# Storing the result in two halves of 64 rows, issued by two engines

## The chip, the cores and the metric

The kernel runs on 8 cores of one Trainium2 chip, with the same program on each core and no exchange between them. The time is device time in microseconds (us) of the slowest core, from the launch to the end of the program; lower is better. A core has a matrix engine (PE), a vector engine (DVE), ScalarE (ACT), GpSimd (POOL) and SyncE (SP), each with its own stream of instructions. They meet only through semaphores. Transfers between HBM and the core's memory are run by 16 DMA engines; SP and ACT each have a queue through which they hand transfers to them.

## The reference

A layer of four parts over x of shape (2, 512, 128): an LSTM over the tokens, band attention with a layer norm on its output, a GRU, and a mixture of 8 experts of which each token uses 2:

```python
x = x + _L0_attn_ref(_L0_cond_ref(x, cond_1024, ...), ...)   # LSTM, then attention
x = x + _L0_ffn_ref(_L0_cond2_ref(cond_1024, x, ...), ...)   # GRU, then experts
# _L0_ffn_ref ends with
out = jnp.einsum('bte,betd->btd', gate_topk, expert_out)
```

## The kernel before

Each core holds one sample's 512 tokens as 4 chunks of 128 and works out the recurrences for all of them by repeated sweeps (13 for the LSTM, 16 for the GRU) that settle on the fixed point. The experts are then computed only for the core's own 128 tokens, and the result that leaves the core is one tile, `sums`, of 128 rows (tokens) by 128 columns in float32: 64 KB, 512 bytes a row.

The order of work on each engine is written out by hand, with waits on semaphores that count up. What bears on the end:

- **DVE**, `weighted_sum` (lines 924 to 949): it multiplies each expert's rows by the token's gate and adds them up in two running sums; line 947 joins them, line 949 (the helper at line 921) adds expert 7. Each step adds 1 to `sums_ready`, and the last makes it `NE + 2` = 10.
- **SP**, `store` (lines 374 to 376): it waits for `sums_ready` to reach 10 and issues the transfer of all of `sums` to `out`; a landed transfer adds 16 to `stored`. `is_stored` (line 379) waits for that 16, at the very end of SP's stream.
- **ACT**, `experts` (lines 532 to 550): its last step is `units(4)`, a ReLU (line 536). After it ACT has no more arithmetic.
- `general_path` (line 330): every engine waits for `settled_step` to reach 3 (DVE's test that the sweeps have settled), loads the flag `settled` into a register (line 335) and branches on it (line 338). For these inputs the sweeps have settled, so the branch goes past `stages`, a second version of the work that runs full sweeps.
- The block's exit (line 63): each engine drains and reports, and the last exchange of semaphores releases all five. SP's report comes behind `is_stored`.

ACT issues one transfer in this kernel, that of `small` at line 460, in its first microsecond; SP issues all others.

Of the kernel before, what the change touches and what calls it, by code (L numbers as in the profile page):

```python
# [38 lines left out]
B, T, D = 2, 512, 128  # L39
# [8 lines left out]
NE, HID = 8, 256  # L48
# [13 lines left out]
def recurrent_kernel(nc: bass.Bass, t_in, out: bass.AP):  # L62
    with ExitStack() as ctx:
        def sb(name, shape, dt=F32):
            return ctx.enter_context(nc.sbuf_tensor(name, shape, dt))
# [113 lines left out]
        sums = sb("sums", [128, D])  # L179
# [37 lines left out]
        def units_pre(lo, hi):  # L217
            bank, at = UNIT_AT[lo]
            return ps[:, bank, at * CH:(at + hi - lo) * CH]
# [27 lines left out]
        def stage_sem(name):  # L247
            stage_sems.append(sem(name))
            return stage_sems[-1]
# [11 lines left out]
        out_pre, sums_ready = stage_sem("out_pre"), stage_sem("sums_ready")  # L261
        fixed_rows_pre, own_consts, w1_cast = stage_sem("fixed_rows_pre"), sem("own_consts"), sem("w1_cast")
        stored = stage_sem("stored")
# [25 lines left out]
        def wait(eng, s, count):  # L289

            if count > 0:
                eng.wait_ge(s, count)
# [9 lines left out]
        def barrier(eng, side):  # L302
            eng.drain().then_inc(arrived, 1)
            eng.wait_ge(go[side], 1)
            eng.drain()

        def release(sp, side, sems):

            sp.wait_ge(arrived, 4)
            sp.drain()  # L310
            sp.sem_clear(arrived)
            sp.sem_clear(go[1 - side])
            for s in sems:
                sp.sem_clear(range(s[0].num, s[-1].num + 1))
            sp.drain().then_inc(go[side], 1)

        def full_sweeps(eng, sweep, peeled, at_barrier):

            for k in range(peeled):
                sweep(k, NCH)  # L320
                at_barrier(k % 2)
            with eng.Fori(0, FULL_SWEEPS // 2):
                for k in range(peeled, peeled + 2):
                    sweep(k, NCH)
                    at_barrier(k % 2)
# [4 lines left out]
        def general_path(eng, stages, skip=None, before=None):  # L330

            eng.wait_ge(settled_step, 3)
            redo, done = f"redo_{eng.engine.name}", f"done_{eng.engine.name}"
            with eng.register() as flag:
                eng.reg_load(flag, settled[0:1, 0:1])
                if before:
                    before()
                branch = eng.br_ne(flag, 0, on_true=done, on_false=redo)
                if skip:
                    branch.branch_hint(skip)  # L340
            with nc.body(redo, valid_engines=[eng.engine]):
                stages()
                eng.br(done)
            nc.switch_bb(done)
# [5 lines left out]
        @block.sync  # L350
        def _(sp):
            FFN_PIECES = FFN_LOADS // 2

            def load(dst, src, s):
                sp.dma_start(dst, src).then_inc(s, 16)

            load(wx_x[:, 0:FIRST_COLS], t_in["wx_x"][:, 0:FIRST_COLS], first_in)
            load(wx_x[:, FIRST_COLS:], t_in["wx_x"][:, FIRST_COLS:], x_in)
            sp.wait_ge(first_in, 16)
            load(wh[:, :], t_in["Wh"], wh_in)  # L360
            sp.wait_ge(wh_in, 16)
            load(rest[:, :], t_in["rest"], rest_in)
            sp.wait_ge(rest_in, 16)
            w1_in = t_in["W1"].rearrange("e d (k h) -> d e k h", k=KH)
            w2_in = t_in["W2"].rearrange("e (k p) d -> p e k d", p=128)
            for n in range(FFN_PIECES):
                part = slice(n * NE // FFN_PIECES, (n + 1) * NE // FFN_PIECES)
                load(w1[:, :, :].rearrange("p (e k) h -> p e k h", k=KH)[:, part, :, :], w1_in[:, part, :, :], ffn_in)
                sp.wait_ge(ffn_in, 16 * (2 * n + 1))
                load(w2[:, part, :, :], w2_in[:, part, :, :], ffn_in)  # L370
                sp.wait_ge(ffn_in, 16 * (2 * n + 2))
            load(b2[:, :], t_in["b2"], ffn_in)

            def store():
                sp.wait_ge(sums_ready, NE + 2)
                sp.dma_start(out, sums[:, :]).then_inc(stored, 16)

            def is_stored():
                sp.wait_ge(stored, 16)

            store()

            def stages():
                is_stored()
                release(sp, 1, [stage_sems, sweep_sems])
                full_sweeps(sp, lambda k, n: None, L_PEELED, lambda side: release(sp, side, [sweep_sems]))
                release(sp, 0, [sweep_sems])
                release(sp, 1, [sweep_sems])
                full_sweeps(sp, lambda k, n: None, G_PEELED, lambda side: release(sp, side, [sweep_sems]))
                store()  # L390

            general_path(sp, stages)
            is_stored()

        @block.gpsimd
# [63 lines left out]
        def _(act):  # L459
# [25 lines left out]
            def attention(first=0, beside=None):  # L485
                def square(j):
                    act.wait_ge(o_pre, j + 1)
                    wait(act, sq_ready, j)
                    act.activation(squares[:, :], attn(j, 0), ACT.Square,
                                   accum_out=square_sum[:, j:j + 1]).then_inc(sq_ready, 1)  # L490

                def scale(j):
                    act.wait_ge(rstd_ready, j + 1)
                    act.activation(normed[:, j, :], attn(j, 0), ACT.Copy, scale=rstd[:, j:j + 1]).then_inc(norm_step, 1)

                for j in range(first, NCH):
                    take_qkv(j)
                square(0)
                square(1)
                scale(0)  # L500
                square(2)
                square(3)
                if beside:
                    beside()
                scale(2)
# [26 lines left out]
            def experts(at, steps=0):  # L532
                def units(group):
                    lo, hi = UNIT_GROUPS[group]
                    act.wait_ge(hid_pre, group + 1)
                    act.activation(hidden[:, lo:hi, :].rearrange("p u t -> p (u t)"), units_pre(lo, hi),
                                   ACT.Relu).then_inc(hid_ready, 1)

                wait(act, g_h_ready, steps)
                act.activation(h_own[:, :], g_h[:, bass.ds(at + 1, CH)], ACT.Copy).then_inc(h_own_ready, 1)  # L540
                units(0)
                units(1)
                act.wait_ge(gate_step, 3)
                act.activation(shares[:, :], shifted[:, :], ACT.Sigmoid, bias=first_lead[:, 0:1],
                               scale=2.0).then_inc(shares_ready, 1)
                units(2)
                units(3)
                act.wait_ge(gT_pre, 1)
                act.activation(gates_T[:, :], gates_T_pre, ACT.Copy).then_inc(gT_ready, 1)
                units(4)  # L550

            def own_x2(at):

                act.wait_ge(x2_ready, NCH)
                act.activation(x2_own[:, :], x2T[:, bass.ds(at, CH)], ACT.Copy).then_inc(x2_own_ready, 1)
# [27 lines left out]
            attention(1, own_offset)  # L583
            at, = offset
            BESIDE[NCH + 3] = lambda: own_x2(at)
            skip = act.mark_branch_hint_location()
            gru(0, GRU_SWEEPS * NCH, GRU_ROUGH, beside=BESIDE)
            experts(at, GRU_SWEEPS * NCH)

            def stages():  # L590
                barrier(act, 1)
                full_sweeps(act, lstm, L_PEELED, lambda side: barrier(act, side))
                barrier(act, 0)
                attention()
                barrier(act, 1)
                own_x2(at)
                full_sweeps(act, gru, G_PEELED, lambda side: barrier(act, side))
                experts(at)

            general_path(act, stages, skip)  # L600

        @block.vector
# [851 lines left out]
```

## Time and profile before

| | |
|---|---|
| time, median of 3 runs | 132.22 us (131.89 to 132.43) |
| the profiled execution | 132.24 us |
| its span, slowest core (4) | 130.5 us |
| spans of all cores | 129.4 to 130.5 us |
| DVE busy | 118.5 us (91%) |
| PE busy | 114.1 us (87%) |
| ACT busy | 104.7 us (80%) |
| `out<-sums` | 64.0 KB, one issue, 2.7 us to landing |

The span runs from a core's first instruction to its last; the program's time is 1.7 us longer than the longest span. Busy is the time in which an engine works on data; issuing a transfer, waiting and branching don't count. Letters with a q (SPq, ACTq, PEldq) stand for an engine's sequencer, which does those things. The chain of waits follows the work that ended last back from the end.

### The profile page before, as it was taken

How to read it: one execution, taken by the hardware profiler on the slowest of the kernel's cores; microseconds unless marked ns; L12 is line 12 of the kernel's file. 1: busy time of each engine (PE TensorE's matmuls, PEld its weight loads, DVE VectorE, ACT ScalarE, POOL GpSimd, SP SyncE). 2: the span in 40 equal slices, each digit the busy share in tenths (PEclk: the TensorE clock that was granted, in tenths of full speed). 3: DMA queues.
4: the chain of work that ended last, by engine and by line, in shares of the span. 5: the costliest groups of instructions: out<-in, count | busy, mean ns of one | idle time of the engine just before them, and what ended most of it. 6: DMA issues, size and time to landing. Idle time of an engine off the chain costs nothing.

```text
span 130.5 us, 3709 instructions; the slowest of 8 cores (129.4 to 130.5 us)
## 1 busy us (share of the span) xinstructions
PE 114.1 (87%) x1149; PEld 86.2 (66%) x1149; DVE 118.5 (91%) x497; ACT 104.7 (80%) x451; POOL 8.6 (7%) x35
## 2 busy tenths in 40 slices
PE   5989999996878789999778888889989999899980
PEld 1379899893344346897554544568768999677960
DVE  3899999999999999993499999999999999999970
ACT  4379999898998987764679999999999999874700
POOL 7501000000000000043300000000000000000000
PEclk9999999999999999999999999999999999999999
DMA  2625343405300000000000000000000000000001
GB/s 54 185 58 213 86 106 88 120 24 138 101 1 0 0 5 3 0 0 5 3 0 0 0 8 0 0 3 5 3 0 0 0 5 0 5 0 0 5 5 30
DMA packets 4104, 4.10 MB, mean 31 GB/s; under 512 B 232, under 2 KB 3696, under 8 KB 4080
## 3 DMA queue, kind: packets, MB, share of 16 engines
q1 hardware_dynamic: 3936, 3.74, 10.1%
q8 instruction: 10, 0.16, 0.5%
q10 hardware_dynamic: 144, 0.08, 0.4%
q14 instruction: 14, 0.11, 0.4%
HBM read 3.76 MB, written 0.07 MB: 29 GB/s over the span
## 4 chain that ended last, share of the span: by engine, by line
DVE 35%; PE 34%; ACT 13%; issue 11%; DMA 3%; DVEq 1%; SPq 0%
PE ps L1021 33%; DVE g_new L846 5%; DVE g_rough L858 4%; DVE l_c L676 4%; DVE l_d L661 4%; DVE l_ig L654 3%; DMA wx_x<-in_wx_x 3%; ACT l_ifo L477 3%; DVE l_h L649 3%; DVE g_rh L837 2%; ACT l_tc L475 2%; DVE g_d L868 2%; ACT g_rz L525 2%; ACT g_cand L513 2%; ACT g_rz L527 2%
## 5 line engine op out<-in xcount | busy, mean ns | idle before, releaser
L477 ACT ACTIVATE l_ifo<-ps 128x384 f32<-128x384 f32 (+1 forms) x52 | 25.0, 480 | 0.0
L470 ACT ACTIVATE l_g<-ps 128x128 f32<-128x128 f32 (+1 forms) x52 | 14.4, 276 | 6.0 <-PE ps L1021 3.7
L676 DVE TENSOR_TENSOR_SCAN l_c<-l_ifo,l_c,l_ig 128x128 f32<-128x128 f32 (+1 forms) x39 | 18.5, 473 | 0.2
L525 ACT ACTIVATE g_rz<-ps 128x128 f32<-128x128 f32 (+1 forms) x60 | 16.9, 282 | 1.7 <-PE ps L1021 1.0
L513 ACT ACTIVATE g_cand<-ps 128x128 f32<-128x128 f32 (+1 forms) x60 | 17.7, 295 | 0.7 <-PE ps L1021 0.5
L1021 PE MATMUL ps<-warm_rhs 128*128 128x384 bf16 (+1 forms) x59 | 16.0, 367 | 1.5 <-POOL warm_rhs L399 1.5
L527 ACT ACTIVATE g_rz<-ps 128x128 f32<-128x128 f32 (+1 forms) x60 | 16.7, 278 | 0.0
L475 ACT ACTIVATE l_tc<-l_c 128x128 f32<-128x128 f32 (+1 forms) x52 | 15.8, 304 | 0.6
L846 DVE TENSOR_TENSOR g_new<-g_rz,g_cand 128x128 f16<-128x128 f16 (+1 forms) x64 | 15.2, 237 | 0.1
L1021 PE MATMUL ps<-g_rough,gu_parts 128*128 128x128 f16 x80 | 11.7, 222 | 3.0 <-DVE g_rough L858 0.4
L1021 PEld LDWEIGHTS ps<-l_d,wh_parts 128*128 128x128 bf16 x96 | 5.4, 97 | 13.2 <-DVE l_d L661 13.2
L654 DVE TENSOR_TENSOR l_ig<-l_ifo,l_g 128x128 f32<-128x128 f32 (+1 forms) x52 | 13.0, 249 | 0.5 <-ACT l_ifo L477 0.3
L1021 PE MATMUL ps<-l_d,wh_parts 128*128 128x128 bf16 x96 | 9.5, 222 | 4.3 <-DVE l_d L661 3.6
L1021 PE MATMUL ps<-g_rh,rest 128*128 128x128 f32 x64 | 12.6, 278 | 0.0
L1021 PE MATMUL ps<-g_rh,u_neg 128*128 128x128 f32 x56 | 12.4, 302 | 0.0
L858 DVE TENSOR_TENSOR_SCAN g_rough<-g_rz,g_rough,g_new 128x128 f16<-128x128 f16 x24 | 11.7, 488 | 0.0
L858 DVE TENSOR_TENSOR_SCAN g_h<-g_keep,g_h,g_new 128x128 f32<-128x128 f32 x24 | 11.5, 477 | 0.1
L1021 PE MATMUL ps<-l_rough,wh_parts 128*128 128x128 f16 x128 | 11.3, 221 | 0.1
L1021 PEld LDWEIGHTS ps<-g_rough,gu_parts 128*128 128x128 bf16 x80 | 6.2, 97 | 7.6 <-DVE g_rough L858 7.0
L1021 PE MATMUL ps<-g_d,gu_parts 128*128 128x128 bf16 x56 | 10.0, 224 | 1.2 <-DVE g_d L868 0.2
L1021 PEld LDWEIGHTS ps<-g_rh,rest 128*128 128x128 f32 x64 | 9.7, 192 | 0.0
L1021 PE MATMUL ps<-g_rough,gu_neg 128*128 128x128 f16 x56 | 9.7, 219 | 0.0
(185 smaller groups left out, 305.5 us busy)
## 6 DMA issues: line engine op xcount, KB each, us to landing
w<-in_W SPq DMA_DIRECT2D x8, 256.0 KB
rest<-in_rest SPq DMA_DIRECT2D x1, 768.0 KB, 5.1
wx_x<-in_wx_x SPq DMA_DIRECT2D x1, 320.0 KB, 3.8
wh<-in_Wh SPq DMA_DIRECT2D x1, 256.0 KB, 2.7
wx_x<-in_wx_x SPq DMA_DIRECT2D x1, 192.0 KB, 4.2
small<-in_small ACTq DMA_DIRECT2D x1, 80.0 KB, 3.5
out<-sums SPq DMA_DIRECT2D x1, 64.0 KB, 2.7
b<-in_b SPq DMA_DIRECT2D x1, 4.0 KB
```

Source lines behind the costliest of these rows:

```text
L470: act.activation(cell[:, j, :], l_pre(j, 3), ACT.Tanh).then_inc(l_g_ready, 1)
L475: act.activation(tc[:, i, :], l_c[:, i * CH:(i + 1) * CH], ACT.Tanh).then_inc(l_tc_ready, 1)
L477: act.activation(ifo[:, j, :, :].rearrange("p g t -> p (g t)"), l_pre(j, 0, 3), ACT.Sigmoid).then_inc(l_ifo_ready, 1)
L513: act.activation(cand[:, i, :], g_pre(i, 2), ACT.Tanh).then_inc(g_cand_ready, 1)
L525: act.activation(rz[:, j, 0, :], g_pre(j, 0), ACT.Sigmoid).then_inc(g_r_ready, 1)
L527: act.activation(rz[:, j, 1, :], g_pre(j, 1), ACT.Sigmoid).then_inc(g_z_ready, 1)
L654: dve.tensor_tensor(ig[:, j, :], ifo[:, j, 0, :], cell[:, j, :], ALU.mult).then_inc(l_ig_ready, 1)
L661: dve.tensor_tensor(change, state, l_guess(i), ALU.subtract).then_inc(l_d_ready, 1)
L676: dve.tensor_tensor_scan(l_c[:, j * CH:(j + 1) * CH], ifo[:, j, 1, :], ig[:, j, :], l_c[:, j * CH - 1:j * CH] if j else 0.0, ALU.mult, ALU ...
L846: dve.tensor_tensor(new[:, j, :], rz[:, j, 1, :], cand[:, j, :], ALU.mult).then_inc(g_new_ready, 1)
L858: dve.tensor_tensor_scan(h[:, j * CH + 1:(j + 1) * CH + 1], keep[:, j, :], new[:, j, :], h[:, j * CH:j * CH + 1] if j else 0.0, ALU.mult, ...
L1021: return pe.matmul(out_, lhsT, rhs, start=start, stop=True, skip_group_check=True)
```

## The change

The result leaves in two transfers. SP issues rows 0 to 63; ACT, after its own part of `experts`, waits for the same count of `sums_ready` and issues rows 64 to 127 on its own queue. Both add 16 to `stored` when landed, and SP waits for 32. In ACT's stream the new wait and the issue stand ahead of `general_path`, and so ahead of its load of the flag and its branch. The same is done in `stages`, which isn't entered here.

```diff
             def store():
                 sp.wait_ge(sums_ready, NE + 2)
-                sp.dma_start(out, sums[:, :]).then_inc(stored, 16)
+                sp.dma_start(out[0:D // 2, :], sums[0:D // 2, :]).then_inc(stored, 16)
 
             def is_stored():
-                sp.wait_ge(stored, 16)
+                sp.wait_ge(stored, 32)
...
+            def store_half():
+                act.wait_ge(sums_ready, NE + 2)
+                act.dma_start(out[D // 2:D, :], sums[D // 2:D, :]).then_inc(stored, 16)
+
...
             gru(0, GRU_SWEEPS * NCH, GRU_ROUGH, beside=BESIDE)
             experts(at, GRU_SWEEPS * NCH)
+            store_half()
 
             def stages():
...
                 experts(at)
+                store_half()
```

## Rows read from the trace of the kernel before

**Rows 1.** Cores view: span and mean granted clock of cores 4 and 5
```profile
core 4: 130.5 us, clock 1.000
core 5: 129.4 us, clock 1.000
```
**Rows 2.** Chain that ended last, its last pieces: start us, us, what
```profile
126.70 0.30 DVE sums L947
...
127.02 0.35 DVE sums L921
```
**Rows 3.** Timeline of ACT, then SP, from 123.7 us: start us, us, engine, line, operation
```profile
123.74 0.47 ACT L536 ACTIVATE hidden<-ps 128x384 f32<-128x384 f32 x1
...
127.40 0.38 SPq L376 DMA_DIRECT2D out<-sums  x1
```
**Rows 4.** View of the tensor out: the store's landing, core 4, then core 3
```profile
DMA to landing us min/median/max: 2.7/2.7/2.7
...
DMA to landing us min/median/max: 1.9/1.9/1.9
```
**Rows 5.** Lines 335, 338 and 63, core 4: duration ns, first and last start
```profile
L335 ACTq TENSOR_LOAD <-settled x1: 288/288/288, 125.6 to 125.6; - x1
...
L338 ACTq COMPARE_BRANCH  x1: 68/68/68, 125.9 to 125.9; - x1
...
L338 PEldq COMPARE_BRANCH  x1: 493/493/493, 126.2 to 126.2; - x1
...
L338 SPq COMPARE_BRANCH  x1: 50/50/50, 128.4 to 128.4; - x1
...
L63 ACTq DRAIN  x1: 69/69/69, 126.4 to 126.4; - x1
...
L63 SPq COMPARE_BRANCH  x1: 38/38/38, 130.1 to 130.1; - x1
...
L63 ACTq EVENT_SEMAPHORE  x1: 17/17/17, 130.5 to 130.5; - x1
```
**Rows 6.** Windows view, core 4: busy of five engines, PEclk, DMA share, GB/s
```profile
128.28:128.64 0.36, 0.00 (x0) 0.00 (x0) 0.00 (x0) 0.00 (x0) 0.00 (x0) 1.00 0.68 194
128.64:128.92 0.28, 0.00 (x0) 0.00 (x0) 0.00 (x0) 0.00 (x0) 0.00 (x0) 1.00 0.00 0
128.92:129.42 0.50, 0.00 (x0) 0.00 (x0) 0.00 (x0) 0.00 (x0) 0.00 (x0) 1.00 0.14 25
```
**Rows 7.** DMA queues in 126.5:127.1, 127.9:128.2, 128.2:128.62, 128.9:129.38, 129.38:129.45; core 3 in 127.8:128.7
```profile
q14 instruction: 1, 0.01, 5.6%
...
q8 instruction: 1, 0.02, 20.4%
...
q1 hardware_dynamic: 135, 0.06, 49.7%
...
q1 hardware_dynamic: 8, 0.00, 7.0%
...
q14 instruction: 1, 0.01, 49.1%
...
q1 hardware_dynamic: 144, 0.07, 27.0%
```
**Rows 8.** Views of tensors b and small: SP's issue of 8 rows, ACT's of 128
```profile
L355 SPq DMA_DIRECT2D b<-in_b x1: 353/353/353, 36.0 to 36.0; - x1
...
L460 ACTq DMA_DIRECT2D small<-in_small x1: 396/396/396, 0.8 to 0.8; - x1
```
**Rows 9.** DMA queues, core 4 in 0:2 and 0:2.45, core 3 in 0:1.9 and 0:2.7
```profile
q10 hardware_dynamic: 3, 0.00, 1.6%
...
q10 hardware_dynamic: 10, 0.01, 5.1%
...
q1 hardware_dynamic: 3, 0.01, 8.9%
...
q1 hardware_dynamic: 22, 0.06, 29.7%
```

In groups 7 and 9 a line gives the queue, the kind, the number of packets that started in the window, MB, and their time as a share of all 16 DMA engines over the window; queue 1 is SP's, queue 10 ACT's, queues 8 and 14 read instructions.

## Prediction

> **What bounds the kernel now.** I read the spans of the cores first: 129.4 to 130.5 us, clock at full speed on nearly all, so the time is that of core 4 and no stage is held by the throttle [rows 1]. The change touches only what follows the last arithmetic, so the rest of the page (PE and DVE near 90% busy) matters only as the point from which the tail starts. Of the chain of waits I read the last pieces: the joining of the two sums and expert 7's addition, on DVE, one right behind the other, ending at 127.02 + 0.35 = 127.37 us [rows 2]. From there no compute engine does anything. SyncE issues the store at 127.40, for 0.38 us [rows 3], and it lands 2.7 us after its issue began, at 130.1 [rows 4]. SyncE's branch behind its wait for the landing stands at 130.1, and the closing exchange of semaphores runs until 130.5 [rows 5]. So the tail is 3.1 us: 2.7 for the store, 0.4 for the exit. It is latency: 64 KB move in it, and the engines of the queues are empty for much of it.
>
> Where do the 2.7 us go? The windows over the DMA engines say it [rows 6]: from 128.28 to 128.64 the share is 0.68 at 194 GB/s; then none starts for 0.28 us; and from 128.92 to 129.42 there is a second, thin stretch at 25 GB/s. By queue, 135 store packets lie between 128.20 and 128.62 and 8 between 128.90 and 129.38; one is left [rows 7]. 144 packets are 128 rows and 16 completion packets, so each of 16 DMA engines has 8 rows and 1 completion: the 9 late ones are exactly the work of one DMA engine. The semaphore is full only when that engine has reported. Core 3, where all 144 packets lie before 128.7 [rows 7], lands in 1.9 us [rows 4]: one late DMA engine is worth up to 0.8 us, and it is what core 4's store waits for.
>
> What holds it? The same windows show reads of instructions: one on queue 14 in 126.5 to 127.1, one on queue 8 in 127.9 to 128.2, the last on queue 14 in 129.38 to 129.45 [rows 7]; two more of queue 14 lie between. That is five reads, and there are five branches at the end of the general path, from ACT's at 125.9 over PE's at 126.2 to SP's at 128.4 [rows 5], POOL's and DVE's between. Paired in order, each read follows its branch by 1 to 2 us. The queue-8 read took 20.4% of 16 engines for 0.3 us, that is 0.98 us on one engine; starting after 127.9 it ends at 128.9 or a little later, which is where the late packets begin. I take this pairing as likely; the rows don't name the DMA engine.
>
> **The change, part by part.** T is the start of the issue, 127.40 on core 4.
> SyncE's issue gets 64 rows in place of 128. This one of 128 rows costs it 0.38 us [rows 3], one of 8 rows 353 ns [rows 8]: the saving lies between 0 and 0.03 us; I take 0.01.
> ScalarE gets a wait and an issue. Its last activation starts at 123.74 and lasts 0.47, so it stands idle from 124.21 and the wait delays nothing ahead of it [rows 3]. Both engines wait for the same count, so the two issues begin together. Its one issue in this kernel took 396 ns [rows 8], so it ends at 127.80. Queued behind it are its load of the flag (288 ns), its branch and its arrival at the exit; from the start of the load to the end of that drain it now takes 126.4 + 0.07 − 125.6 = 0.87 us [rows 5]. It would arrive at 127.80 + 0.87 = 128.7. Nobody waits for ScalarE but the closing exchange, which SyncE can't enter before the landing at 130.1. The cover is 1.4 us; without it, whatever ScalarE takes beyond it would show one for one. Cost 0.
> Waiting for 32 in place of 16 is the same one instruction: 0.
> Sixteen more completion packets, one per DMA engine. 135 packets took 49.7% of 16 engines over 0.42 us, 25 ns each; the 8 late ones took 7.0% over 0.48 us, 67 ns each [rows 7]. So between 0.01 and 0.07 us on the late engine; I take 0.03.
> The rows: two queues may be filled side by side. If that halves the dense stretch of 0.36 us, the fifteen quick engines finish up to 0.18 us sooner; behind them stands the late engine, with 8 rows still (4 of each half), so on core 4 none of it shows. From the other side, where SP and ACT issued together at 0.8 us, core 4's ACT queue had started 3 packets by 2.0 us and 10 by 2.45, SP's none, and on core 3 SP's had 3 by 1.9 and 22 by 2.7, ACT's none [rows 9]: of two queues issued together one began at least 0.45 and 0.8 us behind the other. Those were large loads on full engines. A half that began 0.5 late would still be through at 129.1, under the late engine's 129.4. I take 0; the bounds are −0.18 and, past that cover, +0.6.
> The Trainium skill, "DMA: Bandwidth & Descriptors", Rules for kernel authors, says of two transfers to disjoint partition halves not to bother: both spread over the same 16 engines and serialize. By its fit of about 2.0 us plus bytes over 436 GB/s a half of 32 KB alone would save an estimated 0.08 us, and if the halves serialize nothing; the sum above stands without either.
> The moved branch: ScalarE's branch goes from 125.9 to 127.80 + 0.3 = 128.1 or 128.2, and with it its read of instructions, from about 127.0 to 129.2 or 129.4 (1.0 us behind as SP's is, or up to 1.2 as its own can be now). Two effects. Ahead of the store one read fewer stands before the queue-8 read; the read that goes took 5.6% of 16 engines over 0.6 us, 0.54 us [rows 7], so the late engine could be free up to 0.54 us sooner. Behind, a read of 0.54 us more falls on the stretch from 129.2 in which the late engine sends its last rows and reports: up to 0.54 us later. If every read goes to that engine, the two cancel within what I can say. I take 0, with ±0.5 for the range.
> Sum: −0.01 + 0.03 + 0 + 0 = +0.02 us on a span of 130.5. The profiled execution took 132.24 us, 1.7 more than its span, and stands on the median of the runs (132.22, between 131.89 and 132.43). Forecast 132.24 + 0.02, or 132.3 us.
>
> **The rivals.**
> Faster: the late engine goes. One read fewer ahead of the rows, and 4 rows in each of two queues taking turns, would let each core land its store as core 3 does, in 1.9 us. The core that issues last counts, and I take core 4's 127.4 for it, so the span would be 127.4 + 1.95 + 0.4 = 129.75, 0.75 less: 131.5 us. For it: core 3 lands in 1.9 us [rows 4], so the late engine isn't a must. Against it: the queue-8 read, the longest, stays where it is, and all eight cores would have to escape, since the slowest counts.
> Slower: the second half comes late. If the generation of packets for two queues is shared, the later half starts 0.8 us or more behind, as on core 3 at the start [rows 9], and its 4 rows on the late engine meet ScalarE's and SyncE's reads. It decides from the point where that half's rows would pass 129.4, that is, from a delay of about 0.8 us for the quick engines, or of about 0.5 if the two reads stand ahead of its completion. Price 0.5 to 0.9 us: 132.9 us.
> No effect because the chain isn't what I think: the store might be bound by its receipt alone. Then the halves land together with the whole and the time is 132.2 us; this is the same number as my forecast.
>
> **How the numbers follow.** Forecast (with the last rival) 0.74, faster 0.12, slower 0.14. About 0.5%, 0.66 us, is what a measurement of this kernel can tell from no change. The forecast's own range is 131.8 to 132.8 (±0.5 of the moved read); it holds nearly all of its 0.74. The slower rival at 132.9 and the upper part of the faster one are partly in reach: range 131.7 to 132.9. For the bound of 0.66 us, half of each rival's chance falls short of it, and the runs' own scatter of 0.27 us puts a little of the forecast's outside it: faster 0.08, same 0.82, slower 0.10.
>
> **What would show it.** The issue on ScalarE starts with SyncE's, both near 127.4, and lasts 0.38 to 0.40. Each half lands in 1.9 to 2.8 us; were both 1.5 or less on all cores, the faster rival is right. ScalarE's branch stands near 128.2 and its drain near 128.7, before SyncE's, behind 130.1. In the windows by queue, queue 10 has 72 packets and queue 1 has 72; the step on the rows is wrong if queue 10's begin 0.5 us or more behind. Of the reads of instructions one moves from before the store's packets to about 129.3. The prediction fails if the exit exchange is entered by ScalarE last, or if a landing stretches beyond 3.2 us.

## The result and the profile after

| | before | changed |
|---|---|---|
| median (18 runs each, side by side) | 132.15 us | 132.73 us |
| ratio, with its 95% interval | | 1.0055 (1.0035 to 1.0075) |
| span of the slowest core, profiled execution | 130.5 us | 130.8 us |
| store to its last landing, cores 0 to 7 | 2.7 2.3 2.6 1.9 2.7 2.0 2.0 2.4 | 3.0 2.6 2.9 3.0 2.8 2.8 2.8 2.8 |

Slower by 0.6 us by the medians and 0.7 by the ratio, about at the 0.5% that was named as the limit of what can be told; the interval leaves out 1, that is, no change at all. The ratio and its interval come from the undisturbed executions alone, the medians from all. The predicted 132.3 lies 0.4 below the measured time, the range (131.7 to 132.9) holds it.

The change's own lines, from the view of the tensor `out` on core 3, the slowest of the changed kernel (count: duration ns min/median/max, first and last start):

```profile
L376 SPq DMA_DIRECT2D out<-sums x1: 542/542/542, 127.4 to 127.4; - x1
L554 ACTq DMA_DIRECT2D out<-sums x1: 577/577/577, 127.4 to 127.4; - x1
DMA to landing us min/median/max: 1.9/2.4/3.0
```

Both start at 127.40, as one issue did in [rows 3] on core 4. But SyncE's takes 0.54 us where it took 0.38, with half the rows, and ScalarE's 0.58 where I had 0.40 [rows 8]. The two transfers count up the same semaphore, so the view can't say which half landed when; its largest number is the end of the store, 3.0 us against the 2.7 and 1.9 of [rows 4].

The windows over the same core, to set beside [rows 6] (busy of five engines, granted PE clock, DMA share, GB/s; PE has no work in any of them, so its clock bears on nothing here):

```profile
128.28:128.54 0.26, 0.00 (x0) 0.00 (x0) 0.00 (x0) 0.00 (x0) 0.00 (x0) 1.00 0.01 2
128.54:129.10 0.56, 0.00 (x0) 0.00 (x0) 0.00 (x0) 0.00 (x0) 0.00 (x0) 1.00 0.47 123
129.10:129.60 0.50, 0.00 (x0) 0.00 (x0) 0.00 (x0) 0.00 (x0) 0.00 (x0) 0.83 0.15 25
129.60:130.40 0.80, 0.00 (x0) 0.00 (x0) 0.00 (x0) 0.00 (x0) 0.00 (x0) 0.50 0.06 10
```

The rows begin at 128.54, 1.14 us behind the issue. In the kernel before they began 0.83 behind on this core, and 0.88 on core 4 [rows 6]; core 4 of the changed kernel begins at 1.19, so on both cores it is 0.31 later. The dense stretch is 0.56 us long in place of 0.36. The thin stretch with the late DMA engine is still there, up to 129.6. By queue, in 128.57 to 129.2, then in 129.2 to 129.62, and then from 129.62 on:

```profile
q10 hardware_dynamic: 75, 0.03, 17.9%
q1 hardware_dynamic: 72, 0.03, 17.2%
q14 instruction: 1, 0.01, 6.4%
...
q14 instruction: 1, 0.01, 11.0%
q10 hardware_dynamic: 5, 0.00, 5.2%
q1 hardware_dynamic: 5, 0.00, 1.7%
...
q14 instruction: 1, 0.01, 3.2%
```

5 and 5 are 4 rows and 1 completion of each half: again the work of one DMA engine. The read of instructions in the first of these windows started at 128.57 and took 6.4% of 16 engines for 0.63 us, that is 0.65 us on one engine, up to 129.22; the late packets begin there. The branches, the drain and the exit, to set beside [rows 5]:

```profile
L338 ACTq COMPARE_BRANCH  x1: 76/76/76, 128.3 to 128.3; - x1
L338 SPq COMPARE_BRANCH  x1: 50/50/50, 128.6 to 128.6; - x1
...
L63 ACTq DRAIN  x1: 29/29/29, 128.9 to 128.9; - x1
L63 SPq COMPARE_BRANCH  x1: 38/38/38, 130.4 to 130.4; - x1
```

ScalarE's branch moved to 128.3 and its drain to 128.9, well ahead of SyncE's 130.4. So ScalarE isn't what the exit waits for; the store's landing is.

### The profile page after: what moved, and what is told of

The parts are those of the page before. It is cut to its first block, busy times and chain, and to the rows that moved or that the text cites. A ratio compares the mean times of both kernels' runs of the same rounds, so it can differ in the third digit from the quotient of the medians.

```text
span 130.8 us, 3710 instructions; the slowest of 8 cores (130.1 to 130.8 us)
## 1 busy us (share of the span) xinstructions
PE 114.2 (87%) x1149; PEld 86.7 (66%) x1149; DVE 118.7 (91%) x497; ACT 104.8 (80%) x451; POOL 8.6 (7%) x35
## 4 chain that ended last, share of the span: by engine, by line
PE 37%; DVE 34%; ACT 14%; issue 11%; DVEq 1%; POOL 1%; POOLq 0%
PE ps L1027 36%; DVE g_new L852 5%; DVE g_rough L864 4%; DVE l_c L682 4%; DVE l_d L667 4%; DVE l_ig L660 3%; ACT l_ifo L477 3%; DVE l_h L655 3%; DVE g_rh L843 2%; ACT l_tc L475 2%; ACT g_cand L513 2%; ACT g_rz L525 2%; DVE g_d L874 2%; ACT g_rz L527 2%; ACT g_rz L528 2%
```

## Experiments

Two theories stood at first. A: two engines that issue at the same moment hold each other up. B: ScalarE's moved branch puts its read of instructions on the end of the store. A third was added later, that a transfer of 64 rows is slow by itself. Each ratio is to the kernel before, on the same chip as the run.

### ScalarE's branch ahead of its half

```diff
             experts(at, GRU_SWEEPS * NCH)
-            store_half()
...
             general_path(act, stages, skip)
+            store_half()
```

> The change, with one difference: ScalarE takes its branch of the general path first, as in the kernel before, and issues its half of the store behind it. The two issues still start together. Theory A (two issues at the same moment slow each other, and the rows start later): as the changed kernel, ratio about 1.005 to the kernel before, both issues 0.54 to 0.58 us long, landings 2.6 to 3.0 us. Theory B (the moved branch puts one more instruction read on the end of the store): back to the kernel before, ratio 1.000, landings of 1.9 to 2.7 us. If each has a share: about 1.0025.

Measured: ratio 1.0075 (1.0029 to 1.0122). The branch of ScalarE is back at 125.8 on core 4, and its store still takes as long:

```profile
L338 ACTq COMPARE_BRANCH  x1: 76/76/76, 125.8 to 125.8; - x1
...
DMA to landing us min/median/max: 1.9/2.4/2.9
```

Issues of 0.54 and 0.58 us, last landings of 2.6 to 3.3 us on the eight cores, 2.9 in the mean as against 2.8. The executions scattered more than those of the result, so the ratio is loose, but its interval leaves out the 1.000 of B. Moving the branch back gives nothing back: B falls.

### The late branch without the second transfer

```diff
+            def late_branch():
+                act.wait_ge(sums_ready, NE + 2)
+                act.activation(normed[...], x2T[:, :], ACT.Copy).then_inc(lagged, 1)
+                act.wait_ge(lagged, 1)
...
+            late_branch()
             general_path(act, stages, skip)
```

> The kernel before, one transfer of 128 rows by SyncE, but ScalarE waits for the finished sums and does one activation of 128x512 (into a tile that nothing reads any more) before its branch, so that the branch stands about 0.9 us behind the start of the store, as in the changed kernel. Theory A: nothing changes, ratio 1.000, landing 1.9 to 2.7 us. Theory B: its instruction read falls on the end of the store, landing 2.4 to 3.0 us on all cores, ratio 1.003 to 1.005.

Measured: ratio 1.0005 (0.9953 to 1.0056), issue 0.38 us, landings 2.1 2.0 2.6 2.4 2.1 1.9 2.6 2.5, mean 2.3 us as before. In the profiled execution core 2 ran 2 us behind the others before its store, so I read from it only times that start at each core's own issue. ScalarE's branch stands 1.1 us behind the issue on core 4 (128.7 against 127.60). The late branch alone costs nothing that shows, from the other side the same answer: not B.

### No branches: the whole store

```diff
         def general_path(eng, stages, skip=None, before=None):
-            eng.wait_ge(settled_step, 3)
+            return
...
```

The hints to the branches on ScalarE, DVE and PE go too.

> The kernel before without the general path on any engine: no load of the flag, no branch, and no fallback for inputs that don't settle. Left out: only that fallback. If reads of instructions behind the branches hold up the one late DMA engine: no read of instructions within the store, all 144 packets in one dense stretch, landing about 1.6 us on all cores, time 131.1 to 131.4 us. If the late engine has another cause (receipt of the write alone): landing stays at 1.9 to 2.7 us, time within 0.3 us of the kernel before.

Measured: 131.75 us, ratio 0.9963 (0.9919 to 1.0006). On all eight cores the store lands in

```profile
DMA to landing us min/median/max: 1.6/1.6/1.6
```

against 1.9 to 2.7 with the branches. In the windows of core 4, issue at 127.71, there is one dense stretch and nothing behind it:

```profile
127.71:128.58 0.87, 0.00 (x0) 0.00 (x0) 0.00 (x0) 0.00 (x0) 0.00 (x0) 1.00 0.00 0
128.58:128.94 0.36, 0.00 (x0) 0.00 (x0) 0.00 (x0) 0.00 (x0) 0.00 (x0) 1.00 0.62 182
128.94:129.30 0.36, 0.00 (x0) 0.00 (x0) 0.00 (x0) 0.00 (x0) 0.00 (x0) 1.00 0.00 0
```

That shows the late DMA engine to be due to the general path's end (its branches and the reads of instructions behind them): mean 2.33 − 1.6 = 0.7 us of the store. The time fell by less than expected, 0.45 us by the medians with an interval that just takes in no change, since without the branches the store is issued 0.15 to 1.0 us later (mean 127.85 against 127.22). Why is open; on core 4 the 0.3 us of it is there by 118 us already, long before any branch. In the next run the mean issue is at 127.76, so the two can be compared with each other.

### No branches: the two halves

The same edit in the changed kernel.

> The changed kernel without the general path on any engine (left out: the fallback for inputs that don't settle). Beside the one before it, this shows what two issues at once cost with no instruction reads near. Theory A: both issues 0.54 to 0.58 us, first rows 0.3 to 0.6 us later than with one issue, second landing 2.0 to 2.1 us, time 0.4 to 0.5 us above the whole store without branches. Theory B: no cost left, the two within 0.1 us.

Measured: 132.21 us, 0.46 above the run before it (ratio to the kernel before 0.9988, 0.9944 to 1.0033; the two ratios' intervals overlap, so the landings decide and not the time). Issues 0.53 and 0.57 us, last landing 2.0 to 2.1 us on all cores: 0.45 us more than the whole, with no read of instructions near. So here the price of the two halves is their own. Core 4, issue at 127.51, packets in 127.5 to 128.95 and in 128.95 to 129.3:

```profile
q1 hardware_dynamic: 77, 0.03, 8.4%
...
q10 hardware_dynamic: 80, 0.03, 35.0%
q1 hardware_dynamic: 3, 0.00, 0.8%
```

All 80 packets of ScalarE's half start when 77 of SyncE's 80 have started. So it is on the even cores. On the odd ones the halves interleave; core 1, issue at 127.82, in 127.8 to 129.12 and in 129.12 to 129.6:

```profile
q1 hardware_dynamic: 44, 0.02, 5.6%
q10 hardware_dynamic: 1, 0.00, 0.1%
...
q10 hardware_dynamic: 79, 0.03, 24.9%
q1 hardware_dynamic: 36, 0.01, 9.9%
```

ScalarE's first row starts when about half of SyncE's packets have started, 0.17 us behind SyncE's first (0.26 on the even cores). Yet the last landing is 2.0 us there and 2.1 on the even cores: whether the packets alternate or queue up, the 160 of them take 0.53 to 0.57 us, where the 144 of the whole took 0.33 to 0.42.

### One half alone, and the whole by ScalarE

Both without the branches. Theory A now stands in three forms: A1, two engines that issue at the same moment hold each other up; A2, a transfer of 64 rows is slow by itself; A3, ScalarE's queue is the slow one.

```diff
-                sp.dma_start(out, sums[:, :]).then_inc(stored, 16)
+                sp.dma_start(out[0:D // 2, :], sums[0:D // 2, :]).then_inc(stored, 16)
```

> Without the general path, only rows 0 to 63 are stored, by SyncE (left out: the other half of the result, and the fallback). A1 and A3: issue 0.36 to 0.38 us, first rows 0.85 us behind it, landing 1.5 us, that is 0.1 less than the whole. A2: issue 0.54 us, landing 1.8 to 2.1 us.

Measured: issue 0.53 us and a landing of 1.8 us on all cores, with nothing beside it:

```profile
L376 SPq DMA_DIRECT2D out<-sums x1: 532/532/532, 128.2 to 128.2; - x1
DMA to landing us min/median/max: 1.8/1.8/1.8
```

Half the data takes 0.15 us longer to issue and lands 0.25 us later than all of it (1.83 us against 1.58, before rounding). Theory A1 falls as the cause of the long issue: it is there with one. The time, 132.40 us (ratio 1.0005, 0.9955 to 1.0055), would not have told.

```diff
-                sp.wait_ge(sums_ready, NE + 2)
-                sp.dma_start(out, sums[:, :]).then_inc(stored, 16)
+                pass
...
+                act.wait_ge(sums_ready, NE + 2)
+                act.dma_start(out, sums[:, :]).then_inc(stored, 16)
```

> Without the general path, all 128 rows issued by ScalarE, nothing by SyncE (left out: the fallback). A1 and A2: issue about 0.40 us, landing 1.6 us, as from SyncE. A3: issue 0.58 us, first rows 1.3 to 1.5 us behind it, landing 2.0 us.

ScalarE's issue of all 128 rows took 0.36 us and landed in 1.6 us, as SyncE's; the time was 131.75 us (ratio 0.9986, 0.994 to 1.0033). Its queue isn't slow: A3 falls.

### Both halves by SyncE, and ScalarE's half staggered

Both against the two halves without the branches. First SyncE issues its second half right behind the first, and ScalarE nothing:

```diff
                 sp.dma_start(out[0:D // 2, :], sums[0:D // 2, :]).then_inc(stored, 16)
+                sp.dma_start(out[D // 2:D, :], sums[D // 2:D, :]).then_inc(stored, 16)
...
-            store_half()
```

> Without the general path, both halves issued by SyncE, one right behind the other (left out: the fallback for inputs that don't settle). Theory A1 (two sequencers that issue at the same moment hold each other up): each issue 0.35 to 0.38 us, the first rows 0.85 us behind the first issue as with one transfer, the second half's 0.4 us behind those, second landing 1.9 to 2.0 us from the first issue. Theory A2 (a transfer of 64 rows is itself slower): issues of 0.54 us, second landing 2.4 us or more. Theory A3 (ScalarE's queue is the slow one): both issues as under A1.

Core 4's two issues in the timeline (start us, us):

```profile
127.76 0.53 SPq L376 DMA_DIRECT2D out<-sums  x1
128.34 0.59 SPq L377 DMA_DIRECT2D out<-sums  x1
```

The second half landed 1.9 us behind its own issue, so 2.5 us behind the first.

Then ScalarE has a copy of 512 columns ahead of its half:

```diff
                 act.wait_ge(sums_ready, NE + 2)
+                act.activation(normed[...], x2T[:, :], ACT.Copy).then_inc(lagged, 1)
+                act.wait_ge(lagged, 1)
                 act.dma_start(out[D // 2:D, :], sums[D // 2:D, :]).then_inc(stored, 16)
```

> Without the general path, two halves from two engines, but ScalarE does an activation of 128x512 between its wait and its issue, so that it issues some 0.65 us behind SyncE (left out: the fallback). A1: both issues back at 0.35 to 0.40 us, SyncE's half lands in 1.5 us, ScalarE's 1.5 us behind its own issue, so 2.15 us from SyncE's issue. A2: both issues stay at 0.54 to 0.58 us, landing 2.7 us from SyncE's issue. A3: SyncE's 0.38, ScalarE's 0.58 us.

Core 4:

```profile
127.77 0.53 SPq L377 DMA_DIRECT2D out<-sums  x1
127.77 0.63 ACT L555 ACTIVATE normed<-x2T 128x512 f32<-128x512 f32 x1 [3.21 <-DVE sums L930]
128.43 0.56 ACTq L557 DMA_DIRECT2D out<-sums  x1
```

Apart by 0.66 us, both issues stay long, and each half lands 1.8 to 1.9 us behind its own issue: again not the meeting, but the half. From SyncE's issue that is 2.5 us, where A2's 2.7 had been expected. Times 133.01 and 132.65 us (ratios 1.0029, 0.997 to 1.0088, and 1.0025, 0.9969 to 1.0081), which alone would tell nothing.

### 112 rows and 16 rows at the same moment

```diff
-                sp.dma_start(out[0:D // 2, :], sums[0:D // 2, :]).then_inc(stored, 16)
+                sp.dma_start(out[0:112, :], sums[0:112, :]).then_inc(stored, 16)
...
-                act.dma_start(out[D // 2:D, :], sums[D // 2:D, :]).then_inc(stored, 16)
+                act.dma_start(out[112:D, :], sums[112:D, :]).then_inc(stored, 16)
```

> Without the general path, SyncE stores rows 0 to 111 and ScalarE rows 112 to 127 at the same moment (left out: the fallback for inputs that don't settle). The half alone has shown an issue of 0.53 us in place of 0.38, so the price lies in the transfer's shape. If every count of rows but 128 pays it: both issues 0.53 to 0.58 us, first rows 1.1 to 1.5 us behind. If only 64 does, or if it goes with the rows per DMA engine: SyncE's 112 rows (7 per engine) 0.38 to 0.45 us, ScalarE's 16 (1 per engine) 0.35 or over 0.6 us.

Without the branches, core 4:

```profile
127.76 0.35 SPq L376 DMA_DIRECT2D out<-sums  x1
127.76 0.39 ACTq L554 DMA_DIRECT2D out<-sums  x1
```

Two engines issue at once and both are short. All had landed in 1.8 us on every core, against 1.6 for one transfer and 2.0 to 2.1 for the halves. So a second transfer at the same moment costs 0.2 us of landing, and the 64 rows of each the other 0.25. The time was 131.98 us (ratio 0.9995, 0.9981 to 1.001). This split was not run with the branches in place.

### Twelve stores in the idle time of SyncE

In the kernel before, from 37 us on, one at a time and each waited for.

```diff
+            probes = [(0, n, 0, D) for n in (128, 112, 96, 80, 64, 48, 32, 16)]
+            probes += [(64, 128, 0, D), (0, 128, 0, D // 2), (0, 64, 0, D // 2), (0, 128, 0, D)]
+            for n, (r0, r1, c0, c1) in enumerate(probes):
+                sp.dma_start(out[r0:r1, c0:c1], ident[r0:r1, c0:c1]).then_inc(probed, 16)
+                sp.wait_ge(probed, 16 * (n + 1))
```

> The kernel before, with twelve extra stores in the 90 us in which SyncE is idle, from 37 us on, one at a time, each waited for: 128, 112, 96, 80, 64, 48, 32 and 16 rows of 512 bytes from row 0, rows 64 to 127, then 128 rows of 256 bytes, 64 rows of 256 bytes, and 128 of 512 again, from the identity tile into the result, which the real store overwrites at the end. The half alone took 0.53 us to issue and the 112 and 16 rows 0.35 and 0.39. If 64 is a slow count by itself: only the three transfers of 64 rows take 0.5 us or more, all others 0.33 to 0.38. If a group of counts is slow (powers of two below 128, say): 32 and 16 are slow too, against the 16 rows seen. If it was the place at the end of the kernel (an instruction not yet read in) and not the count: all twelve take 0.33 to 0.38 us. Time: within 0.3 us of the kernel before in all three cases.

Timeline of SyncE, core 0 (start us, us), in the order of the list:

```profile
36.66 0.38 SPq L386 DMA_DIRECT2D out<-ident  x1
38.25 0.34 SPq L386 DMA_DIRECT2D out<-ident  x1
39.86 0.33 SPq L386 DMA_DIRECT2D out<-ident  x1
41.39 0.32 SPq L386 DMA_DIRECT2D out<-ident  x1
42.87 0.54 SPq L386 DMA_DIRECT2D out<-ident  x1
44.72 0.32 SPq L386 DMA_DIRECT2D out<-ident  x1
46.13 0.31 SPq L386 DMA_DIRECT2D out<-ident  x1
47.52 0.32 SPq L386 DMA_DIRECT2D out<-ident  x1
49.86 0.47 SPq L386 DMA_DIRECT2D out<-ident  x1
51.65 0.36 SPq L386 DMA_DIRECT2D out<-ident  x1
53.14 0.47 SPq L386 DMA_DIRECT2D out<-ident  x1
54.85 0.35 SPq L386 DMA_DIRECT2D out<-ident  x1
```

Only the fifth, ninth and eleventh are long, and these are the three of 64 rows: from row 0 or from row 64, of 512 or 256 bytes. It is so on all eight cores. The distance from a start to the next is the landing and 0.02 us: 1.59 for 128 rows, 1.61, 1.53 and 1.48 for 112, 96 and 80, then 1.85 for 64, then 1.41 and 1.39 for 48 and 32. Half of the data as 128 rows of 256 bytes (the tenth) is issued in 0.36 us and lands in 1.5. The 16 rows at 47.52 needed 2.34: in 47.4 to 48.6 a 16 KB read of instructions stands beside them,

```profile
q8 instruction: 1, 0.02, 5.6%
```

so even there one read cost a small store almost 1 us. Each of the eight cores has one such read beside one of its twelve stores, and on each it is this store that is late: by 0.6 to 1.65 us. The largest is core 2's, of 32 rows, with 3.06 us to the next start (the two starts, and the read in 46.5 to 49.7):

```profile
46.71 0.31 SPq L386 DMA_DIRECT2D out<-ident  x1
...
49.77 0.31 SPq L386 DMA_DIRECT2D out<-ident  x1
...
q8 instruction: 1, 0.02, 2.4%
```

The time was that of the kernel before (ratio 0.9979, 0.9939 to 1.0018).

### The test of the sweeps earlier

An attempt to take the reads out of the store's way: PE transposes the largest change ahead of expert 4, and DVE reduces and compares it ahead of the next additions.

```diff
                 expert(3)
-                expert(4)
                 if beside:
                     pe.wait_ge(sums_ready, 2)
                     beside()
+                expert(4)
```

> The kernel before, one transfer, but the test that the sweeps have settled is done some 0.6 us sooner: PE transposes the largest change ahead of expert 4, and DVE reduces it and compares ahead of expert 4's addition. POOL, PE and ScalarE branch that much earlier, and so their reads of instructions end before the store's rows start. Where PE's read is what holds one DMA engine: landing 1.9 to 2.0 us on all cores, time 0.4 to 0.6 us less, ratio 0.996. If it isn't: landing 1.9 to 2.7 us, ratio 1.000.

Measured: landings 1.7 to 2.2 us, mean 1.9 against 2.3, but a ratio of 0.9989 (0.9972 to 1.0006). The landing is better, about as expected; of its 0.4 us most went again, since the store was issued 0.3 us later. On core 0 the last addition moved from 126.73 to

```profile
126.95 0.35 DVE L921 SCALAR_TENSOR_TENSOR sums<-ps,gates,sums 128x128 f32<-128x128 f32 x1
```

for experts 4 to 7 now stand behind the transpose. No faster version is shown.

The same edit in the changed kernel.

> The same earlier test of the sweeps in the changed kernel, with its two halves. If the price of the halves and PE's late read add up: this stays 0.4 to 0.7 us above the one before it, landing 2.4 to 2.6 us. If the halves only hurt beside PE's read: the same time as the one before it.

Measured: ratio 1.0042 (1.0029 to 1.0056), landings 2.6 to 3.1 us, 0.75 us of time above the run before it (132.68 against 131.93). In the halves the earlier reads gain nothing, although the queue-8 read is over before their rows begin on most cores. The traces show which read holds them. All times are us behind the core's issue, cores 0 to 7; a read's end is its start and its time in the trace, and the late packets are the last 9 of the whole and the last 10 of the halves, which is the work of one DMA engine where one is late:

| | |
|---|---|
| before: queue-8 read ends | 1.52 1.13 1.45 0.87 1.55 0.93 1.02 1.29 |
| late packets begin | 1.51 1.23 1.43 1.21 1.53 1.21 1.17 1.27 |
| landing | 2.68 2.26 2.60 1.94 2.71 2.00 2.01 2.42 |
| changed: queue-8 read ends | 1.31 1.16 0.95 0.88 1.12 1.05 1.33 1.47 |
| queue-14 read behind DVE's branch ends | 1.80 1.63 1.71 1.83 1.80 1.82 1.72 1.78 |
| late packets begin | 1.80 1.65 1.73 1.82 1.79 1.82 1.75 1.86 |
| landing | 2.97 2.64 2.89 2.97 2.82 2.77 2.76 2.79 |
| changed, test earlier: queue-8 read ends | 0.59 0.86 0.89 0.90 0.74 1.14 1.27 0.72 |
| queue-14 read behind DVE's branch ends | 1.80 1.63 1.73 1.90 1.62 1.80 1.75 1.89 |
| late packets begin | 1.80 1.65 1.75 1.90 1.71 1.80 1.75 1.88 |
| landing | 2.92 2.62 2.74 3.09 2.71 2.78 2.79 3.05 |

In the kernel before, the landing follows the end of the queue-8 read by 1.0 to 1.2 us on every core. In the halves it no longer does. There the late packets begin within 0.1 us of the end of the queue-14 read that starts 1.15 to 1.6 us behind DVE's branch, and so 1.15 to 1.6 us behind the issue; it is the same with ScalarE's branch moved back. The whole's rows begin at 0.83 to 0.88, ahead of that read, those of the halves at 1.13 to 1.20 and 1.30 to 1.46, beside it. That the read belongs to DVE's branch is again the order of events; that it shares a DMA engine with the late rows follows from the times, as the trace doesn't name the engine.

## Why the prediction held, and which of its steps didn't

- **What bounds the end.** Right. The store's landing sets the end in both kernels, and the late DMA engine is real: without branches the landing is 1.6 us on all cores. That a read of instructions is what holds it was inferred from the order of events; it now rests on that run, on the stores that met a read in the idle time, and on the table above, in which the landing follows the end of the queue-8 read on all eight cores.
- **"SyncE's issue gets 64 rows ... the saving lies between 0 and 0.03 us".** This step failed. I bounded it by 128 and by 8 rows and took the counts between for lying between. The issue of 64 rows takes 0.54 us, 0.16 more, and the first rows start 0.31 us later behind it.
- **"Its one issue in this kernel took 396 ns".** Failed for the same reason: that was one of 128 rows. ScalarE's half took 577 ns; the cover of 1.4 us over its drain held all the same (128.9 against 130.4).
- **"The rows ... I take 0; the bounds are −0.18 and, past that cover, +0.6".** The value was wrong, the bound was not. Without branches the halves end 0.45 us behind the whole: 0.25 for 64 rows, 0.2 for the second transfer. The cover was wrong too. I let the late engine's 129.4 hide a later start, as if only the queue-8 read could hold that engine. Where that read is long this nearly held: core 4 itself went from 2.7 to 2.8 us. But in the halves the late rows wait for the next read, behind DVE's branch, and this one meets every core: core 3, which had escaped, went from 1.9 to 3.0. In the mean it is 2.33 to 2.84 us, +0.5. That this is as much as without the branches is a coincidence of means, as with the earlier test the halves cost 0.9 us of landing (1.9 to 2.8). How much of the +0.5 would be left with 64-row transfers avoided but the branches kept is open.
- **Two halves on the same 16 engines.** That two transfers to disjoint partition halves share the engines and gain nothing (Trainium skill, "DMA: Bandwidth & Descriptors", Rules for kernel authors) agrees with the trace: 160 packets take 0.53 to 0.57 us, one queue behind the other on half of the cores and interleaved on the rest. The estimate by the page's fit, which is one for transfers issued from GpSimd, was 0.08 us less for a half alone; it differs from the measurement: the half alone lands 0.25 us later than the whole. The measurement decides.
- **Sixteen more completion packets, +0.03.** No run shows them apart from the 0.2 us of a second transfer. In the signs I then wrote 72 packets for each queue; 64 rows and 16 completions are 80, as each queue showed.
- **The moved branch, 0 with ±0.5.** Right in its value: the late branch alone gives 1.0005, and with the branch back in its place the halves are no faster (1.0075). But neither of the two effects of 0.54 us shows, so it isn't that they cancel: the queue-8 read ends 0.9 to 1.5 us behind the issue with one read fewer ahead of it, as it did before.
- **The sum** of +0.02 us had to be +0.45 to +0.5; measured +0.6. The range held by 0.2 us, and by luck: its upper end came from the ±0.5 of the moved branch and from the slower rival, and the cost lay elsewhere. Of the rivals the slower one had nearly the right price, but not its mechanism: the second half's first row starts 0.16 to 0.27 us behind the first half's and not 0.8, the first half is late as well, by its shape, and the read that both meet is DVE's, not ScalarE's or SyncE's. My sign against the step on the rows, a start of queue 10 that is 0.5 us or more behind, did not appear although the step was wrong. I gave "within 0.5%" 0.82 and slower 0.10; the measured 0.55%, with an interval on both sides of 0.5, deserved more on the slower side.

## What to carry to other kernels

This store at the end of the kernel is latency, not bandwidth: splitting it between two queues added 0.2 us for the second transfer and hid nothing. Bound the price of a changed shape by rows of that very shape, not by a larger and a smaller one; where the trace has none, a dozen waited-for transfers in an idle queue measure it in one run. A delay on one of 16 DMA engines is no cover under which later work can hide: look which read of instructions starts next, since rows that begin 0.3 us later met that one. And compare the delay core by core, as a mean over cores with different causes can agree by chance.

## What the runs showed of the hardware that I had not expected

- A transfer of 64 rows is issued in 0.47 to 0.54 us on SyncE (0.57 to 0.59 right behind another) and 0.55 to 0.58 on ScalarE, and lands 1.8 us (256-byte rows: 1.7) behind the start of its issue. Of 16, 32, 48, 80, 96, 112 and 128 rows, all are issued in 0.31 to 0.39 us on SyncE; on ScalarE 128 rows took 0.36 and 16 rows 0.39. Those on SyncE that met no read of instructions landed in 1.4 to 1.6. Why 64 is special is open.
- Two transfers issued at the same moment by two engines share the DMA engines, one queue behind the other on some cores and interleaved on others. A second one cost 0.2 us of landing, even where both were short to issue.
- Reads of instructions near a small transfer cost it 0.3 to 1.65 us where they held it, and by the packets it is the work of one DMA engine that is late. In this kernel's stores at the end the late packets began where one particular read ended.
